# First chunk of a fused graph-attention and GIN kernel: order of the operands, place and time of the x2 pass, place of the score product

## The diff under test

The score product of chunk 0 moves from between the two halves of the turning of x to behind all projections, and the projections of the first two groups move in front of the second half. The exponents of the rows (uw) move from the opening to the end of chunk 0. x2 is loaded into the place of chunk 0's adjacency rows once they are turned, and the loading of chunk 1's adjacency no longer waits for x2 but for the score product. Products, first and second halves are spread over the blocks otherwise; four blocks of chunk 0 are narrow instead of three, and their x2 products are added in front of block 4 instead of at the end. ScalarE's shares of the comparisons in chunk 0 become 12, 10, 11, 11, 11, 11, 9, 10 of 16 (before: 16, then 10).

```diff
-ACT_FIRST = 10
-X2_FROM = 3
+ACT_FIRST = (12, 10, 11, 11, 11, 11, 9, 10)
+X2_FROM = 4
...
-        x2raw = xT.rearrange("p (t f) -> p t f", f=F)
+        x2raw = mask[:, 0:K, :].rearrange("p s j -> p (s j)").bitcast(F32).rearrange("p (t f) -> p t f", f=F)
...
-            sp.wait_ge(xw_sums, NC)
-            sp.wait_ge(adj_landed[K - 1], 16 * NB)
+            sp.wait_ge(turned, K)
             for b in (0, 2, 1, 3):
                 sp.dma_start(x2raw[b * Q:(b + 1) * Q, :, :].rearrange("p (c k) f -> p c (k f)", k=K),
...
             pool.partition_all_reduce(topall[:], top[:], P, RMAX).then_inc(topall_ready, 1)
+            pool.wait_ge(s_first_sums, 1)
+            load_chunk(1)
             pool.wait_ge(x2_top, 1)
...
             pool.wait_ge(x2_second, 1)
-            load_chunk(1)
             load_chunk(2)
...
             turn_x(range(NC // 2))
             pe.wait_ge(w_src_ready, 1)
-            pe.wait_ge(xt_even, 1)
-            for h in range(H):
-                last = pe.matmul(ps[:, 4 + h, :], w_src_all[:, h, :], xT[:, 0:CH], start=True, stop=True)
-            last.then_inc(s_first_sums, 1)
+            project(range(2))
             pe.wait_ge(x_landed[1], 16 * NB)
             turn_x(range(NC // 2, NC))
...
+            project(range(2, NC))
+
             pe.wait_ge(xw_ready, 6)
             pe.wait_ge(ds_ready, 6)
+            for h in range(H):
+                last = pe.matmul(ps[:, h, :], w_src_all[:, h, :], xT[:, 0:CH], start=True, stop=True)
+            last.then_inc(s_first_sums, 1)
...
                     if first and c == X2_FROM:
                         pe.wait_ge(x2_second, 1)
+                        for t in range(K):
+                            for c2 in range(X2_FROM):
+                                for k in range(K):
+                                    add_x2(par, t, c2, k, False)
...
-                        if done and first:
-                            for c2 in range(X2_FROM):
-                                for k in range(K):
-                                    mm = add_x2(par, t, c2, k, c2 == X2_FROM - 1 and k == K - 1)
...
             def open_stage():
                 product(0)
                 product(1)
+                dve.wait_ge(s_turned, 1)
+                dve.tensor_copy(s_rows[:], ps[:, 6, 0:P]).then_inc(s_row_ready, 1)
                 turn(0, 0, 2)
                 second_parts(0)
                 second_parts(1)
                 turn(0, 0, 3)
-                product(2)
-                product(3)
 
             def feed_first_chunk(c):
-                if c == 1:
+                if c == 0:
+                    for j in (2, 3, 4):
+                        product(j)
+                if c == 2:
+                    second_parts(2)
                     x2_maximum()
-                    second_parts(2)
+                    product(5)
                     second_parts(3)
+                if c == 3:
+                    second_parts(4)
                     x2_scales()
-                if c == 2:
-                    product(4)
-                    product(5)
-                if c == 3:
+                if c == 4:
+                    product(6)
                     x2_rest()
-                if 3 <= c < 5:
-                    for j in (2 * c - 2, 2 * c - 1):
-                        second_parts(j)
-                if c == 3:
-                    for j in (6, 7):
-                        product(j)
+                    product(7)
+                    second_parts(5)
+                if c == 6:
+                    second_parts(6)
+                    second_parts(7)
+                if c == 7:
+                    row_exponents()
...
-                    if first and c == 0:
-                        dve.sem_inc(dve_steps, 1)
-                    else:
-                        for k, h in steps[act_count(n, c):]:
+                    if first and c == 1:
+                        mask_group(n, par, 0)
+                    for k, h in steps[act_count(n, c):]:
...
-                    if c > 0:
+                    if c > (1 if first else 0):
                         mask_group(n, par, c - 1)
```

More of the change, by code:

```diff
@@ L321, in hp_bank @@
         def hp_bank(g):
-            return 2 * ((g + 2) % 4)
+            return 4 + 2 * (g % 2) if g < 4 else 2 * (g % 4)
         steps = [(k, h) for k in range(K) for h in range(H)]
@@ L331, in act_count @@
                 return ACT_STEPS
-            return len(steps) if c == 0 else ACT_FIRST
+            return ACT_FIRST[c]
         pool_tiles, dve_tiles = (0,), tuple(range(1, K))
@@ L521, in turn_x, with project @@
                     last.then_inc(xt_turned, 1)
+            def project(groups):
+                for g in groups:
+                    if g % 2 == 0:
+                        pe.wait_ge(xt_even, g // 2 + 1)
+                    else:
+                        pe.wait_ge(xt_odd, g // 2 + 1)
+                    if 2 <= g < 4:
+                        pe.wait_ge(xw_ready, g - 1)
+                        pe.wait_ge(ds_ready, g - 1)
+                    elif 4 <= g < 6:
+                        pe.wait_ge(xt_even, 4)
+                        pe.wait_ge(xt_odd, 4)
+                    elif g >= 6:
+                        pe.wait_ge(xw_ready, g - 3)
+                        pe.wait_ge(ds_ready, g - 3)
+                    for half in range(2):
+                        for k in range(2):
+                            t = g * K + 2 * half + k
+                            last = pe.matmul(ps[:, hp_bank(g) + half, k * 256:k * 256 + F + 2 * H],
+                                             xT[:, t * P:(t + 1) * P], wext[:], start=(k == 0), stop=(k == 1),
+                                             skip_group_check=True)
+                    last.then_inc(xw_sums, 1)
             pe.wait_ge(ident_ready, 1)
@@ L526, in _ @@
             pe.wait_ge(w_src_ready, 1)
-            pe.wait_ge(xt_even, 1)
-            for h in range(H):
-                last = pe.matmul(ps[:, 4 + h, :], w_src_all[:, h, :], xT[:, 0:CH], start=True, stop=True)
-            last.then_inc(s_first_sums, 1)
+            project(range(2))
             pe.wait_ge(x_landed[1], 16 * NB)
             turn_x(range(NC // 2, NC))
-            for g in range(NC):
-                if g % 2 == 0:
-                    pe.wait_ge(xt_even, g // 2 + 1)
-                else:
[L538 to L553, removed]
@@ L555, in _ @@
-            pe.wait_ge(wt_landed, 16 * (2 * L + 1))
+            project(range(2, NC))
             pe.wait_ge(xw_ready, 6)
             pe.wait_ge(ds_ready, 6)
+            for h in range(H):
+                last = pe.matmul(ps[:, h, :], w_src_all[:, h, :], xT[:, 0:CH], start=True, stop=True)
+            last.then_inc(s_first_sums, 1)
+            pe.wait_ge(wt_landed, 16 * (2 * L + 1))
+            pe.wait_ge(xw_ready, 7)
+            pe.wait_ge(ds_ready, 7)
             for j in range(2 * L + 2):
-                last = pe.transpose(ps[:, 6 + j // 4, (j % 4) * P:(j % 4 + 1) * P], wraw[:, j, :], ident[:])
+                last = pe.transpose(ps[:, 4 + j // 4, (j % 4) * P:(j % 4 + 1) * P], wraw[:, j, :], ident[:])
@@ L560, in _ @@
             last.then_inc(wt_turned, 1)
+            pe.wait_ge(xw_ready, NC)
             pe.wait_ge(ds_ready, NC)
-            pe.transpose(ps[:, 4, 0:P], s_cols[:], ident[:]).then_inc(s_turned, 1)
-            pe.wait_ge(xw_ready, NC)
+            pe.transpose(ps[:, 6, 0:P], s_cols[:], ident[:]).then_inc(s_turned, 1)
+            pe.wait_ge(s_first, 1)
             pe.wait_ge(wt_ready, 1)
@@ L688, in turned_x, with projected @@
                 act.activation(xT[:, g * CH:(g + 1) * CH], ps[:, g % (NC // 2), :], ACT.Copy).then_inc(xt_even, 1)
[L690 to L696, removed]
+            def projected(g):
                 act.wait_ge(xw_sums, g + 1)
@@ L702, in _ @@
                     ACT.Copy).then_inc(xw_ready, 1)
+            turned_x(0)
+            turned_x(2)
+            projected(0)
+            projected(1)
+            turned_x(4)
+            turned_x(6)
+            for g in range(2, NC):
+                projected(g)
+            act.wait_ge(s_first_sums, 1)
+            act.activation(s_all[:, 0, :, :], ps[:, 0:H, :], ACT.Copy).then_inc(s_first, 1)
             def greater(n, par, c, k, h):
@@ L717, in compare_first @@
             def compare_first():
[L719 to L722, removed]
                 act.wait_ge(exp_ready, 1)
@@ L725, in compare_first @@
                 act.activation(vz[:, 1], d_cols[:], ACT.Exp, scale=SLOPE).then_inc(vz_ready, 1)
-                act.wait_ge(exp_ready, 3)
-                act.activation(uw[:, 0], uw[:, 0], ACT.Exp).then_inc(uw_ready, 1)
-                act.activation(uw[:, 1], uw[:, 1], ACT.Exp, scale=-1.0).then_inc(uw_ready, 1)
                 act.wait_ge(wt_turned, 1)
                 act.activation(wt[:].rearrange("p l n -> p (l n)"),
-                               ps[:, 6:8, :].rearrange("p b n -> p (b n)"), ACT.Copy).then_inc(wt_ready, 1)
```

(91 more changed lines are left out.)

## What the kernel has to compute

```python
def gat(h, adj, W, a):                      # h: 4096 x 128, adj: 4096 x 4096, 4 heads of 32
    hp = (h @ W).reshape(n, H, FH)
    s = einsum('nhf,hf->hn', hp, a[:, :FH]); d = einsum('nhf,hf->hn', hp, a[:, FH:])
    e = leaky_relu(s[:, :, None] + d[:, None, :], 0.2)
    attn = softmax(where(adj > 0, e, -inf), axis=2)
    return elu(einsum('hij,jhf->ihf', attn, hp))
x = layernorm(x + gat(x, adj, W, a))
ax1, ax2 = adj @ x, adj @ x2                # each (2 + eps) * ax, then three relu layers
x = layernorm(x + concat(mlp1(ax1), mlp2(ax2)) @ Wm.T + bm)
```

## The kernel as it stood

| | before |
|---|---|
| time, median of three | 736.48 us (736.38 to 737.12) |
| time of the profiled execution | 737.38 us |
| its span | 735.3 us |
| TensorE (PE) busy | 675.7 us, 92% |
| VectorE (DVE) busy | 526.8 us, 72% |
| ScalarE (ACT) busy | 525.8 us, 72% |
| GpSimd (POOL) busy | 229.8 us, 31% |
| PE busy from 40 to 50 us, 70 to 80 us | 0.56 us, 5.78 us |
| PE busy from 100 to 130 us | 30.00 us |

### One profiled run, no edit

One profiled execution on the slowest core, in us unless ns is written; L12 is line 12 of the kernel. 1 busy time (PEld: TensorE's weight loads), 2 busy tenths in 40 slices (PEclk: granted clock), 3 DMA queues, 4 the chain that ended last, 5 costly groups with the idle time before them and its releaser, 6 DMA issues.

```text
span 735.3 us, 16942 instructions
## 1 busy us (share of the span) xinstructions
PE 675.7 (92%) x7121; PEld 554.6 (75%) x7121; DVE 526.8 (72%) x875; ACT 525.8 (72%) x743; POOL 229.8 (31%) x237
## 2 busy tenths in 40 slices
PE   4537599899999999999999999999999999999994
PEld 3537599799999999999999999999984454544542
DVE  1898976998999899899899899989876011111102
ACT  1799997999989999998999898999622233222223
POOL 4000960529509427445653251441411000000000
PEclk9858899999999999999999999999999999999999
DMA  8991999907905913931950100010014103333001
GB/s 176 92 221 74 85 128 212 109 2 200 104 2 179 109 17 119 143 43 45 195 65 1 59 16 2 2 30 2 2 70 189 29 15 144 143 144 128 16 15 29
DMA packets 33062, 61.67 MB, mean 84 GB/s; under 512 B 4576, under 2 KB 26464, under 8 KB 30560
## 3 DMA queue, kind: packets, MB, share of 16 engines
q0 software_dynamic: 18432, 16.79, 24.6%
q1 hardware_dynamic: 14560, 43.85, 18.0%
HBM read 94.11 MB, written 16.84 MB: 151 GB/s over the span
## 4 chain that ended last, share of the span: by engine, by line
PE 87%; DVE 4%; issue 2%; POOL 0%; ACT 0%; DVEq 0%; ACTq 0%
PE ps L593 33%; PE ps L603 30%; PE ps L642 15%; PE ps L624 6%; PE ps L632 2%; DVE ring L1019 2%; DVE ring L1000 1%; PE ps L570 1%; DVE x2top L924 1%; PE ps L650 0%; POOL x2top L468 0%; DVE stats L1132 0%; DVE sums L1128 0%; ACT s_all L815 0%; DVE moments L1136 0%
## 5 line engine op out<-in xcount | busy, mean ns | idle before, releaser
L706 ACT ACTIVATE ring<-s_all,dbig 128x512 fp8e4<-128x512 f32 x590 | 432.7, 860 | 28.6 <-PE ps L593 27.0
L593 PE MATMUL ps<-parts,ring 128*128 128x132 f16 x4096 | 416.9, 223 | 36.3 <-DVE ring L1000 27.9
L603 PE MATMUL ps<-parts,maskT 128*128 128x260 f16 (+1 forms) x2048 | 390.1, 272 | 0.0
L593 PEld LDWEIGHTS ps<-parts,ring 128*128 128x128 fp8e4 x4096 | 325.3, 98 | 63.5 <-issue 37.2
L1019 DVE TENSOR_SCALAR ring<-s_all,dneg 128x512 uint8<-128x512 f32 x434 | 226.5, 616 | 19.3 <-PE ps L593 19.3
L603 PEld LDWEIGHTS ps<-parts,maskT 128*128 128x128 fp8e4 x2048 | 162.8, 98 | 0.0
L1000 DVE TENSOR_TENSOR ring<-ring,maskT 128x2048 int32<-128x2048 int32 x64 | 151.8, 2373 | 5.4 <-ACT ring L706 5.2
L1128 DVE TENSOR_TENSOR sums<-ps,xs 128x512 f32<-128x512 f32 x8 | 5.5, 692 | 133.2 <-PE ps L632 133.2
L642 PE MATMUL ps<-maskT,mask 128*128 128x512 fp8e4 x384 | 89.6, 387 | 0.0
L460 POOL DMA_DIRECT2D mask<-in_adj_dram x128 | 78.9, 635 | 31.0 <-DVE parts L938 18.6
L820 ACT ACTIVATE s_all<-ps,bias 128x512 f32<-128x512 f32 x48 | 33.0, 687 | 60.9 <-PE ps L624 60.9
(11 more groups left out here) (112 smaller groups left out, 354.1 us busy)
## 6 DMA issues: line engine op xcount, KB each, us to landing
mask<-in_adj_dram POOLq DMA_DIRECT2D x128, 128.0 KB, 13.7
mask_words<-maskT SPq DMA_DIRECT2D x6, 2048.0 KB, 7.5
maskT<-mask_words SPq DMA_DIRECT2D x4, 2048.0 KB, 9.1
s_all<-s_rows SPq DMA_DIRECT2D x7, 1024.0 KB, 10.4
ring<-mask_words SPq DMA_DIRECT2D x2, 2048.0 KB, 10.9
xs<-in_x_dram SPq DMA_DIRECT2D x8, 256.0 KB, 6.7
mask<-in_L_gnn_x_dram SPq DMA_DIRECT2D x4, 512.0 KB, 7.4
x_sums<-sums SPq DMA_DIRECT2D x8, 256.0 KB, 9.1
```

Of the source, the lines that this page charges most:

```text
L593: mm = pe.matmul(ps[:, bank, at:at + HB], ringf8[:, c % RING, h, cols, k], head_parts[:, c * K + k, h], start=(c == 0 and k == 0 and (h == ...
L603: mm = pe.matmul(ps[:, 2 * t + 1, HB:HB + width], maskTf8[:, par, c, cols, k], z_x2_part[:, c * K + k, r, 0:width], start=False, stop=done ...
L706: return act.activation(ringf8[:, c % RING, h, :, k], s_all[:, par, h, :], ACT.Relu, bias=dbig[:, c * K + k, h:h + 1], scale=STEP_GAIN, sa ...
```

## Timing with the edit

The kernel now needs 1.3% less time.

| | before | after |
|---|---|---|
| time, median of 4 runs | 736.69 us (736.38 to 737.12) | 728.72 us (726.74 to 728.98) |
| after / before | | 0.987 (95% interval 0.9844 to 0.9895) |
| time of the profiled execution | 737.38 us | 728.49 us |
| its span | 735.3 us | 726.5 us |
| last of chunk 0 on TensorE | 127.6 us | 119.9 us |

The change is about 8 us faster, and 7.7 us of that are there when chunk 0 ends. From 160 to 600 us TensorE is busy 437.8 of 440 us; before, it was 460.9 of 462.3 us from 137.7 us on the earlier trace rows. The first fence is the timeline of TensorE in chunk 0 after the change, cut to the instructions behind a wait and the x2 products (start us, length us, instruction, idle time before and its releaser).

The account below looks back on a forecast made before the run. The prediction took TensorE, fed by VectorE in chunk 0, as the bound. Block 4 at about 85 us plus four wide blocks of about 7.5 us end chunk 0 near 115 us, 12 to 13 us earlier: 724.5 us, range 720.5 to 731.

Parts of the forecast that it names:

- what TensorE gains in chunk 0 comes off the end: TensorE, busy 460.9 of 462.3 us from 137.7 us on: each microsecond its closed run starts earlier shortens the total.
- block 0 at 46 us: Chunk 0's first block on TensorE, begun at 49.45 us before, was to begin at 46 us.
- the products follow the narrow block 3: Chunk 0 on TensorE: x2 adds for four blocks take 7.2 us before block 4, which begins at about 85 us.
- the first products come about 4 us earlier: Opening: score product (4.30 us) and eviction (1.88 us) stop delaying projections, so exponentials and first products come about 4 us earlier.
- the mask steps of blocks 1, 2 and 3 end near 53, 65 and 71 us: VectorE in chunk 0: mask-step ends from adding up its instructions in the new order, x2's maximum and rest standing later.
- chunk 0 near 115 us: End of chunk 0 on TensorE: four wide blocks at about 7.5 us each after block 4's start, 12 to 13 us earlier.
- gives nothing: Chunk 1's adjacency lands long before it is needed, but no wait for it stood on the path: no gain.
- an all-or-nothing risk of 15 us: x2's load behind chunk 1's adjacency could land 15 us late and stall VectorE, for 739 us; slower given 0.05.
- the 12 us forecast: Gain at the end of chunk 0, forecast as 12 to 13 us; total time forecast as 724.5 us.
- an earlier start of TensorE's closed run: Chunk 0: TensorE's pause-free run, from 83.7 us before, starts earlier, each microsecond coming off the end.

## Looking back

### Why the time fell by 8 us, and not by 12

**The main cause.** The x2 products of the narrow blocks (those of chunk 0 that are first taken without x2) used to stand at the end of chunk 0, where each microsecond of them made it longer. They now stand in front of a block for which TensorE would otherwise wait, so they cost little there. Two runs show it from both sides. In the changed kernel, putting these products alone back at the end gave 737.33 us, as slow as the kernel before (ratio 1.0003), against 728.72 us with the change. There TensorE waited 6.2 us in front of block 4 and then did that block at a granted clock of 0.70. With the products in front of it, block 4 began only 1.2 us later (90.1 instead of 88.9 us) and ran at full clock, and 7.3 us of products were gone from the end: 7.3 - 1.2 + 2.4 = 8.5 us by this estimate, and chunk 0 ended 8.2 us earlier. In the kernel before, moving its three blocks' products alone in front of block 3, where TensorE had idled 7.9 us, gave 729.66 us, 0.9884 of the kernel before; the whole change has 0.987. In the profiled execution of that kernel chunk 0 ended 7.2 us earlier, 1.2 us of it by an opening that happened to run faster. The rest of the change adds up to nearly nothing, not because its parts do nothing but because they cancel: the moved score product brings 3 to 4.4 us, and about as much or more is lost to a late x2 (below).

The place matters by the wait that lies there, not by the block's number: four narrow blocks with their products in front of block 4, alone in the kernel before, took 737.4 us (ratio 0.9989), since there the wait lay one block earlier. In the changed kernel x2 is ready at 80.4 us, TensorE is done with block 3 at 82.9 us, and the mask of block 4 ends at 88.1 us: there the wait would lie in front of block 4.

**What the prediction had right.** It forecast 724.5 us, with 720.5 to 731 us as its range; 728.72 us was measured. It said that what TensorE gains in chunk 0 comes off the end: chunk 0 ended 7.7 us earlier, and the time fell by 8.0 us. It put block 0 at 46 us (45.8 us in the trace) and had the products follow the narrow block 3, in front of block 4. It had the first products come about 4 us earlier by the moved score product; with that product put back, block 0 began 4.3 us later, and the kernel lost 3.0 us, and 4.4 us where x2 was on time. It had the mask steps of blocks 1, 2 and 3 end near 53, 65 and 71 us and chunk 0 near 115 us; that is what the changed kernel did once chunk 1's adjacency was held back until x2 had landed (51.7, 63.8, 69.7 and 114.9 us).

**The step that failed** is the claim that the early load of chunk 1's adjacency "gives nothing", and with it the sum that has the mask steps of blocks 2 and 3 end near 65 and 71 us. That load is not neutral: it is on the DMA engines just when x2 is loaded. The transfers of x2 took 13.6 us in the median instead of 7.4 us, VectorE waited 5.0 us for them at the maximum of x2, ScalarE 4.8 us for the scale, the two mask steps ended at 68.9 and 74.8 us, and x2 was ready at 80.4 instead of 77 us. So chunk 0 ended at 119.9 us where 115 us was forecast. With the adjacency's load held back until x2 had landed, and nothing else changed, both waits were gone, chunk 0 ended at 114.9 us, and the time was 722.35 us. The prediction did name this load as a way to end slower, but as an all-or-nothing risk of 15 us, and left it out of the sum; in the trace the wait was a third of that. So the time lies within the range, but the gain was 8.0 of the 12 us forecast.

The forecast of the cause was also thinner than it looked. It told the gain as an earlier start of TensorE's closed run. It named no wait in front of block 4 that the products would fill, and it didn't say that the same edit to the x2 products, made alone, would bring nearly all of it, though the 7.89 us of waiting and the 5.4 us of products stood in its own rows.

**What stays open.** What the new order of VectorE's work and ScalarE's new shares of the comparisons bring by themselves is not shown. From the ends of chunk 0, undoing the products' place costs 8.2 us, undoing the opening 4.5 us, and the late x2 costs 5.0 us: 8.2 + 4.5 - 5.0 = 7.7 us, the whole difference, but such single steps need not add up.

### What to carry to other kernels

Look for work without a deadline that stands at the end of a stage, and move it to where the bounding engine waits for its feeder and the work's own operands are ready; four moved lines, alone in the kernel before, were worth as much here as the whole rearrangement (0.9884 against 0.987 of its time). Find that place by the wait in the trace, since one block further the same edit brought nothing. A load started earlier "because the space is free" can delay the one that is needed next, as it did here by 6 us in the median: order loads by need, and hold back the large one that nobody waits for.

### What the runs showed of the hardware

A wait of TensorE can cost more than its length. In the changed kernel with the x2 products put back at the end, a wait of 6.2 us was followed by a granted clock of 0.70 over the next 8.0 us, and the first groups of four products took 0.60 us instead of 0.40 us; behind a wait of 2.6 us, in the kernel before with its products in front of block 3, the first group took 0.40 us. The length of the wait alone doesn't decide. The first group behind two waits of 2.69 us in chunk 1, in the kernel before and in the same kernel with four narrow blocks and their products in front of block 4:

```profile
137.67 0.55 PE L593 MATMUL ps<-parts,ring 128*128 128x132 f16 x4 [2.69 <-DVE ring L1000]
```
```profile
138.76 0.40 PE L597 MATMUL ps<-parts,ring 128*128 128x132 f16 x4 [2.69 <-DVE ring L1000]
```

The granted clock was 0.61 over the 4.3 us behind the first and 1.00 over the 6.2 us behind the second. The windows of the changed kernel around its wait of 9.45 us show a slow start again:

```profile
59.60:69.00 9.40, 0.00 (x0) 0.02 (x1) 9.40 (x11) 6.25 (x9) 1.35 (x1) 0.75 1.03 308
69.00:76.00 7.00, 6.99 (x75) 7.00 (x76) 6.93 (x14) 5.38 (x4) 0.00 (x0) 0.60 0.17 70
76.00:83.00 7.00, 7.00 (x121) 7.00 (x119) 7.00 (x5) 7.00 (x11) 2.32 (x5) 1.00 0.16 10
```

A granted clock of 0.60 there lies between the two levels of 1.2 and 2.4 GHz, the mean of a slow and a full part: up to 74.2 us each group of four products and the two behind it take 0.66 us, and 0.36 us from 74.7 us on. In an estimate of what filling a wait is worth, this belongs in the sum: with the products put back at the end, chunk 0 ended at 128.1 us where 125 us was expected, and by the clock of 0.70 about 2.4 us of that are an estimate of what the wait cost beyond its length.
